# Layer 1 attention in units of two token tiles, its block buffers cleared by transfers

## What was changed

Layer 1's attention is done in units of two tiles: four units, with pieces of 32 KB of 32 by 16 chunks of 64 bytes. Scores, softmax, turning and weighing handle a whole unit at a time, in four banks of PSUM. Queries and keys of tiles 0 to 2 are projected within steps 5 to 7 of the expert loop, their values and tiles 3 to 5 at the ends of steps 5 to 9, and the scores of unit 0 are computed after step 9. Tiles 6 and 7 are projected after unit 0's values are weighed. The block buffers, four of 2,048 KB, are cleared by transfers from a row of zeros on SyncE's queue rather than by GpSimd. The keys lie in a buffer of their own. SyncE reads all queries and values and the keys of units 0 and 1; ScalarE's queue reads the keys of units 2 and 3. One split of weights moves from steps 5 and 6 of the loop to steps 3 and 4.

```diff
+    PG = 2 * P // TG
...
+        EARLY = {5: [0], 6: [1], 7: [2], 8: [3, 4], 9: [5]}
+        psPS = [psS[:, 1, :], psS[:, 2, :]]
+        psPT = [psS[:, 3, :], psT[:, 0, :]]
+        psPV = [psT[:, 1, :], psO[:, :]]
...
+        def keys_in(queue, p):
+            if p >= 2:
+                queue.wait_ge(s1_ps, p - 1)
+            queue.wait_ge(packed_out[p % 2], 16 * (p // 2 + 1))
+            for a in range(TG):
+                queue.dma_start(k_in[a * D1:(a + 1) * D1, p % 2, :, :, :].rearrange("p j n w -> p j (n w)"),
+                                scratch[p, a * PG:(a + 1) * PG, 1].rearrange("j d n -> d j n")).then_inc(k_loaded[p % 2], 16)
...
 # SyncE
-            for t in range(NT):
-                b = t % 2
-                sp.wait_ge(packed_lo, t + 1)
-                sp.dma_start(scratch[t] ..., packed[:, b, :, :] ...).then_inc(packed_out[b], 16)
...
-                for a in range(TG):
...
-                    sp.dma_start(rows[:, :, 2 * H1 * a:2 * H1 * (a + 1)], tok[:, 0].rearrange("j d n -> d j n")) \
-                        .then_inc(qk_in[b], 16)
-                    sp.dma_start(rows[:, :, TG * 2 * H1:QKROW], tok[:, 1].rearrange("j d n -> d j n")) \
-                        .then_inc(qk_in[b], 16)
+            sp.wait_ge(w_lo, 4)
+            clear(0, ZQ[0])
+            clear(1, ZQ[1])
+            write_heads(0)
+            queries_in(0)
+            keys_in(sp, 0)
+            sp.wait_ge(pair_used, 5 * NT)
+            clear(2, ZV[0])
+            write_heads(1)
+            queries_in(1)
+            keys_in(sp, 1)
+            sp.wait_ge(basis_sum, NT)
+            clear(3, ZV[1])
+            values_in(0)
+            write_heads(2)
+            queries_in(2)
+            values_in(1)
+            values_in(2)
+            write_heads(3)
+            queries_in(3)
+            values_in(3)
...
 # GpSimd
-                if t == 2:
-                    pool.wait_ge(w_lo, 7)
-                    g.memset(slot(1, 4)[:, 0:4608], 0.0).then_inc(zeroed, 1)
-                if t == 3:
-                    pool.wait_ge(pv, NGR)
-                    g.memset(pt_region[:, 4096:8192], 0.0).then_inc(zeroed, 1)
...
 # TensorE, in experts0
+                    if j == 1 and t in (5, 6, 7):
+                        queries_and_keys(t - 5)
...
 # TensorE, after the steps (VectorE and ScalarE in like order)
             for t in EXPERTS_LEFT:
-                if t == NT:
-                    qkv(0)
-                    qkv(1)
                 experts0(t)
-            for t in range(NT + 1):
-                head_attention(t)
+                for u in EARLY.get(t, []):
+                    if u >= 3:
+                        queries_and_keys(u)
+                    values(u)
+                if t == NT + 1:
+                    head_scores(0)
+            turn(0)
+            head_scores(1)
+            weigh_values(0)
+            for u in (NT - 2, NT - 1):
+                queries_and_keys(u)
+                values(u)
+            turn(1)
+            head_scores(2)
+            weigh_values(1)
+            turn(2)
+            weigh_values(2)
+            head_scores(3)
+            turn(3)
+            weigh_values(3)
...
 # ScalarE, after the loop
+            turned_high(0)
+            exp1(1)
+            heads_out(0)
+            keys_in(act, 2)
+            packed_high(NT - 2)
+            packed_high(NT - 1)
+            turned_high(1)
+            exp1(2)
+            heads_out(1)
+            turned_high(2)
+            keys_in(act, 3)
```

More of the change, by code:

```diff
@@ L153, in build_program @@
         iota1 = wo_region[:, 3352:3352 + NE]
[L155 to L168, removed]
+        heads_in = wkv_region[:, 0:1536].rearrange("p (b n) -> p b n", b=2)
+        packed = [a.bitcast(BF16).rearrange("p (u n w) -> p u n w", u=2, w=2)
+                  for a in (wq_region[:, 2304:3840], v_region[:, 1664:3200])]
+        ZQ = [slot(1, 3), pt_region[:, 4096:8192]]
+        ZV = [slot(4, 6), pt_region[:, 0:4096]]
+        q_bd, v_bd = ([a.bitcast(BF16).rearrange("p (j n) -> p j n", j=PG) for a in z] for z in (ZQ, ZV))
+        k_in = slot(3, 4)[:, 0:1024].bitcast(BF16).rearrange("p (b j n w) -> p b j n w", b=2, j=PG, w=2)
+        ropeA = slot(3, 4)[:, 1024:1536]
+        ropeB = slot(3, 4)[:, 1536:2048]
+        qkb = k_region[:, 3168:3680]
+        e1 = slot(6, 7)[:, 0:512]
+        pn = slot(6, 7)[:, 512:1024]
+        p1T = wq_region[:, 0:1024].bitcast(BF16).rearrange("p (b w n) -> p b w n", b=2, w=2)
+        m1 = slot(6, 7)[:, 1792:1824]
+        r1 = slot(6, 7)[:, 1824:1856]
+        ssub = wkv_region[:, 1536:2048]
         aT = slot(7, 8).bitcast(BF16).rearrange("p (w k h x) -> p w k h x", w=2, k=KE, h=H1)
-        ytmp = pt_region[:, 2560:2816]
-        gbo = pt_region[:, 2816:3072]
+        gbo = wq_region[:, 1024:1280]
         hc = slot(1, 3)[:, 0:2 * HID].rearrange("p (b n) -> p b n", b=2)
@@ L263, in build_program @@
         down_read = sem("down_read")
-        qkv_ps = sem("qkv_ps")
-        qkv_read = sem("qkv_read")
+        qk_ps = sem("qk_ps")
+        v_ps = sem("v_ps")
+        qk_read = sem("qk_read")
+        v_read = sem("v_read")
         packed_hi = sem("packed_hi")
@@ L268, in build_program @@
         heads_ready = sem("heads_ready")
-        zeroed = sem("zeroed")
+        zeroed = [sem(f"zeroed{n}") for n in range(4)]
         packed_out = [sem(f"packed_out{b}") for b in range(2)]
-        qk_in = [sem(f"qk_in{b}") for b in range(2)]
+        q_in = [sem(f"q_in{b}") for b in range(2)]
+        k_loaded = [sem(f"k_loaded{b}") for b in range(2)]
         v_in = [sem(f"v_in{b}") for b in range(2)]
@@ L343, in build_program, with qk_bank, v_bank @@
                 TAIL.append((NP + 3, None))
+        EARLY = {5: [0], 6: [1], 7: [2], 8: [3, 4], 9: [5]}
+        psPS = [psS[:, 1, :], psS[:, 2, :]]
+        psPT = [psS[:, 3, :], psT[:, 0, :]]
+        psPV = [psT[:, 1, :], psO[:, :]]
+        def qk_bank(u):
+            return psM[:, :]
+        def v_bank(u):
+            return psM[:, 0:E] if u < 3 else psS[:, 0, 0:E]
         RB = [(0, 2), (2, NT)]
@@ new lines, in queries_in @@
+            def queries_in(p):
+                if p < 2:
+                    sp.wait_ge(zeroed[p], 16)
+                else:
+                    sp.wait_ge(s1_ps, p - 1)
+                sp.wait_ge(packed_out[p % 2], 16 * (p // 2 + 1))
+                for a in range(TG):
+                    sp.dma_start(q_bd[p % 2][a * D1:(a + 1) * D1, :, 2 * H1 * a:2 * H1 * (a + 1)],
+                                 scratch[p, a * PG:(a + 1) * PG, 0].rearrange("j d n -> d j n")).then_inc(q_in[p % 2], 16)
@@ new lines, in values_in, with clear @@
+            def values_in(p):
+                if p < 2:
+                    sp.wait_ge(zeroed[2 + p], 16)
+                else:
+                    sp.wait_ge(av_ps, p - 1)
+                tok = scratch[p, :, 2].rearrange("(j o) d n -> d j o n", o=TG)
+                for o in range(TG):
+                    sp.dma_start(v_bd[p % 2][o * D1:(o + 1) * D1, :, 2 * H1 * o:2 * H1 * (o + 1)], tok[:, :, o, :]) \
+                        .then_inc(v_in[p % 2], 16)
+            def clear(n_, blocks):
+                sp.dma_start(blocks, d["zeros"].partition_broadcast(P)).then_inc(zeroed[n_], 16)
@@ L511, in _ @@
                     h_low(2 * NT + t - 3)
-                if t == 2:
-                    pool.wait_ge(w_lo, 7)
-                    g.memset(slot(1, 4)[:, 0:4608], 0.0).then_inc(zeroed, 1)
-                if t == 3:
-                    pool.wait_ge(pv, NGR)
-                    g.memset(pt_region[:, 4096:8192], 0.0).then_inc(zeroed, 1)
[L518 to L521, removed]
+                for u in EARLY.get(t, []):
+                    packed_low(u)
+            for u in (NT - 2, NT - 1):
+                packed_low(u)
             def root(n_):
@@ L683, in packed_high @@
             def packed_high(t):
-                b = t % 2
                 act.wait_ge(heads_ready, t + 1)
[L687 to L724, removed]
+                if t >= 4:
+                    act.wait_ge(packed_out[t // 2 % 2], 16)
@@ new lines, in packed_high, with exp1, turned_high @@
+                s.activation(packed[t // 2 % 2][:, t % 2, :, 0], heads_in[:, t % 2, :], ACT.Copy).then_inc(packed_hi, 1)
+            def exp1(p):
+                act.wait_ge(sub_ready, p + 1)
+                if p >= 1:
+                    act.wait_ge(pn_ready, p)
+                s.activation(e1, ssub, ACT.Exp, scale=SCALE1).then_inc(e1_ready, 1)
+            def turned_high(p):
+                act.wait_ge(p1_T, p + 1)
+                if p >= 2:
+                    act.wait_ge(av_ps, p - 1)
+                s.activation(p1T[:, p % 2, 0, :], psPT[p % 2], ACT.Copy).then_inc(p1_hi, 1)
@@ L726, in _, with heads_out @@
+            def heads_out(p):
+                act.wait_ge(av_ps, p + 1)
+                s.activation(aT[:, 0, :, :, p * D1:(p + 1) * D1],
```

(237 more changed lines are left out.)

77 lines of the change are left out of this document (11 added, 66 removed).

## What the kernel has to compute

```python
# layer 0: attention, then routed experts; then, in layer 1 (h: [1, 1024, 256]):
q = (x @ Wq.T + bq).reshape(B, S, H, D)          # H = 16 heads, D = 16
k = (x @ Wk.T + bk).reshape(B, S, H, D)
v = (x @ Wv.T + bv).reshape(B, S, H, D)
q = _apply_rope(q, cos, sin)
k = _apply_rope(k, cos, sin)
qk = jnp.einsum('bshd,bstd->bsht', q, k) / jnp.sqrt(jnp.float32(D))
att = jax.nn.softmax(qk, axis=-1)                # over the 16 heads t of the same token
out = jnp.einsum('bsht,bstd->bshd', att, v)
out = jnp.swapaxes(out, 1, 2).reshape(B, S, E)
return out @ Wo.T + bo                           # then layer 1's experts
```

## Where the time went without the edit

| | before |
|---|---|
| time, median of three | 800.98 us |
| the profiled execution | 799.3 us |
| its span in the trace | 797.5 us |
| TensorE matmul busy | 635.6 us (80%) |
| VectorE busy | 526.8 us (66%) |
| ScalarE busy | 373.6 us (47%) |
| GpSimd busy | 279.9 us (35%) |
| small transfers of 16 KB on SyncE's queue | 128 |
| small transfers of 16 KB on ScalarE's queue | 64 |
| share of TensorE's full clock, mean | 0.912 |

### Profiler output for the unedited kernel

The page is one execution under the profiler, slowest core; times in us unless marked ns, Lnnn a source line. Parts: engine busy times, 40 slices in busy tenths (PEclk is TensorE's granted clock), DMA queues, the critical chain, the costliest instruction groups (busy, mean ns, idle before and its releaser), DMA issues.

```text
span 797.5 us, 13078 instructions
## 1 busy us (share of the span) xinstructions
PE 635.6 (80%) x4712; PEld 420.4 (53%) x4712; DVE 526.8 (66%) x1261; ACT 373.6 (47%) x851; POOL 279.9 (35%) x242
## 2 busy tenths in 40 slices
PE   3857985778888989999999989869545634669997
PEld 1313433546555656666556558759423423447775
DVE  6776676676868687796887863547825343656665
ACT  2443445565656575665775752425331111264442
POOL 3044764333434444453544521435421110133000
PEclk9999997989999999999999999979866665679999
DMA  9300100000201000000000024000044442000000
GB/s 326 143 1 0 53 5 7 2 1 1 107 1 47 1 1 1 1 1 1 1 1 1 2 83 128 1 1 2 20 66 63 75 74 25 1 0 1 15 14 27
DMA packets 65759, 25.92 MB, mean 33 GB/s; under 512 B 54256, under 2 KB 61728, under 8 KB 65440
## 3 DMA queue, kind: packets, MB, share of 16 engines
q1 hardware_dynamic: 48288, 24.04, 10.8%
q10 hardware_dynamic: 17408, 1.05, 1.4%
HBM read 20.89 MB, written 4.19 MB: 31 GB/s over the span
## 4 chain that ended last, share of the span: by engine, by line
PE 47%; DVE 25%; ACT 9%; SPq 8%; issue 5%; DMA 3%; POOL 3%; ACTq 0%; DVEq 0%
PE psS L1317 21%; PE psO L1317 10%; PE psM L1317 7%; PE psT L1429 5%; SPq L423 4%; SPq L421 4%; DVE negmax L999 3%; DVE pt_region L1009 3%; POOL q_region L458 2%; DVE wkv_region L992 2%; ACT wq_region L644 2%; DMA q_region<-packed_heads 1%; PE psT L1317 1%; DMA packed_heads<-wq_region 1%; PE psT L1683 1%
## 5 line engine op out<-in xcount | busy, mean ns | idle before, releaser
L472 POOL TENSOR_TENSOR wq_region<-wq_region,rinv 128x128 f32<-128x128 f32 (+7 forms) x128 | 146.7, 1146 | 167.5 <-DVE rinv L987 167.5
L1317 PE MATMUL psS<-k_region,q_region 128*128 128x512 bf16 (+5 forms) x896 | 169.3, 324 | 18.1 <-POOL q_region L458 5.3
L1317 PE MATMUL psO<-pt_region,v_region 128*128 128x512 bf16 x432 | 115.1, 384 | 25.4 <-DVE wkv_region L992 25.4
L1317 PEld LDWEIGHTS psS<-k_region,q_region 128*128 128x128 bf16 x896 | 86.0, 101 | 81.1 <-issue 19.0
L633 ACT ACTIVATE pt_region<-psT 128x512 bf16<-128x512 f32 (+3 forms) x192 | 87.2, 490 | 83.2 <-PE psT L1429 82.2
L999 DVE TENSOR_REDUCE negmax<-psS 128x1 f32<-128x128 f32 (+7 forms) x128 | 95.7, 748 | 34.2 <-PE psS L1317 33.5
L644 ACT ACTIVATE wq_region<-psS,negmax 128x128 f32<-128x128 f32 (+7 forms) x128 | 95.0, 742 | 46.8 <-DVE negmax L999 46.0
L1009 DVE TENSOR_TENSOR pt_region<-psT,pt_region 128x512 bf16<-128x512 f32 (+3 forms) x192 | 100.5, 551 | 17.5 <-ACT pt_region L633 16.6
L1429 PE MATMUL psT<-ident,wq_region 128*128 128x128 f32 x576 | 87.5, 279 | 3.9 <-DVE pt_region L1009 3.8
L1317 PEld LDWEIGHTS psO<-pt_region,v_region 128*128 128x128 bf16 x432 | 41.4, 99 | 55.6 <-issue 29.7
L1429 PEld LDWEIGHTS psT<-ident,wq_region 128*128 128x128 f32 x576 | 62.9, 143 | 13.4 <-issue 5.7
(11 more groups left out here) (216 smaller groups left out, 1020.2 us busy)
## 6 DMA issues: line engine op xcount, KB each, us to landing
packed_heads<-wq_region SPq DMA_DIRECT2D x8, 384.0 KB, 2.9
q_region<-in_wq SPq DMA_DIRECT2D x1, 2048.0 KB, 12.8
pt_region<-in_wo SPq DMA_DIRECT2D x4, 512.0 KB, 10.4
q_region<-packed_heads SPq DMA_DIRECT2D x128, 16.0 KB, 2.1
k_region<-in_w SPq DMA_DIRECT2D x2, 792.0 KB, 5.8
pt_region<-in_wmod SPq DMA_DIRECT2D x1, 1536.0 KB, 16.0
x<-in_x SPq DMA_DIRECT2D x2, 512.0 KB, 5.5
q_region<-in_wkv SPq DMA_DIRECT2D x1, 1024.0 KB, 8.1
```

Of the source, the lines that this page charges most:

```text
L472: g.tensor_tensor(probs[:, u % 4, 0:w], probs[:, u % 4, 0:w], rinv[:, u % 4:u % 4 + 1].to_broadcast([P, w]), ALU.mult).then_inc(normed, 1)
L1317: return te.matmul(out_, lhsT=lhsT, rhs=rhs, start=start, stop=stop)
```

## Timing with the edit

Run time went down by 2.9%.

| | before | after |
|---|---|---|
| time, median of four | 801.05 us | 777.87 us |
| lowest to highest | 799.37 to 801.48 | 774.41 to 780.62 |
| span of the profiled execution | 797.5 us | 778.8 us |
| first matmul of layer 1's projection (trace) | 677.13 us | 658.35 us |
| from there to the end | 120.4 us | 120.4 us |

The ratio is 0.9712, with a 95% interval of 0.967 to 0.9754: 23 us faster. The profiled execution of the kernel after took 780.62 us and was the slowest of its four; that of the kernel before, at 799.37 us, was the fastest of its four. So the two traces show 18.7 us of the gain. All of it lies ahead of the projection: 677.13 less 658.35 is 18.8 us.

What follows compares the result with a forecast made beforehand. SyncE's issuing of small transfers bounds the stage: 574.85 + 6 + 31 + 9 + 8 + 5 + 2.4 = 636 us against 669; with 3 us for softmax and 5 for larger pieces, about 25 gained: 776 us, range 763 to 794.

Steps and rivals of the forecast that it cites:

- The price of a piece: On SyncE's queue after the expert loop: 64 query and key pieces at 0.49 us each, 31 us.
- strongest rival: A 32 KB piece costs SyncE twice 0.49 us, both late clears stop the queue 12.8 us each: 808 us; slower given 0.08.
- the 5 us allowed for larger pieces: In the stage before layer 1's projection: pieces of 512 chunks may be slower than those of 256, 5 us.
- The clear: On SyncE's queue ahead of the values: a clear takes 12.8 us at most, 8 counted for the last.
- Three exposed writes of two tiles' heads: On the chain through SyncE's queue: three exposed writes at 3 us each add 9 us.
- the last landing: At the end of the chain through SyncE's queue: the last piece lands after 2.4 us.
- The late start: In the expert loop: products of two tiles and the rest enter a full TensorE, about 6 us.
- The wait for tiles 6 and 7: After the expert loop: the last two tiles' projections start only after unit 0's values are weighed, 5 us.
- The end of the last unit: Just before layer 1's projection: the last unit's softmax is twice as wide, some 3 us more.

## Afterwards

### Why the prediction was right

The main cause is the number of small transfers. Before the change the chain of waits ran through SyncE issuing 128 pieces of 16 KB, one every 0.49 us. After it, 56 pieces of 32 KB lie on the chain, one every 0.53 us where nothing holds them, and the stretch from the write that heads the chain to the last scores fell from 94.1 to 57.2 us. With each piece read as two again and all the rest of the change kept, the kernel took 805.4 us, 0.8% more than before, where the change alone took 778: the whole gain of 23 us was gone, and more. The bytes were the same, so the gain is bound to the count. Not all of the 27 us between these two are the count, though. In the trace 19.3 us are the longer issuing of the first 48 pieces made 96, and 7.4 a write that came to lie directly behind a clear and landed late.

The head start is the second condition. Without the projections inside steps 5 to 7 of the expert loop the kernel took 790.2 us, so 12 us of the 23 were lost again (14.6 by the ratios to the kernel before, timed beside each). The trace shows how: the write that heads the chain came 5.6 us later, and lay behind a clear, which cost another 6.8. The two conditions are not shares of a sum, since each keeps the same queue from standing on the chain. What the wider operations of TensorE and VectorE are worth by themselves no run isolates.

The forecast was 776 us against 777.87 measured: the stage bound by SyncE's issuing, and shorter because fewer pieces are issued. That mechanism was right. That the number came out so close is in part luck. Its terms erred in both directions and cancelled for the most part, and what did not cancel is hidden by the choice of executions: by the two traces the gain was 18.8 us and not the 25 forecast, and only the medians make it 23. The terms:

- The price of a piece (31 us for 64 pieces at 0.49 us) was about right in kind. The forecast had named as its strongest rival that a piece of twice the size costs twice 0.49 us, with both late clears stopping the queue for 12.8 us each, and a kernel of 808 us. A piece cost 0.53 us, so that did not come. (The rival's own terms add up to some 821 us; 808 comes out only if the clears stay at 8 us and the 5 us allowed for larger pieces are kept.) The last eight values run beside the chain, so 56 pieces counted, 29.7 us at 0.53; but the queue stood for 8.2 us more in them, 37.9 in all.
- The clear (8 us, as if it stopped the queue) was mis-stated. It is issued in 0.5 us, and what it costs is that pieces behind it are held: the first eight values took 9.23 us. With the two late clears done by GpSimd they took 5.02 and the stage fell by 5.5 us, though by the ratios the time (772.9 us) could not be told from that of the kernel after.
- Three exposed writes of two tiles' heads (9 us) took 3.5, 4.0 and 5.9, which is 13.4, and the last landing 5.5 instead of 2.4. The forecast priced them at what a write of half the size (2.9) and the last piece (2.34) had taken before. Why they land later is only in part known. The last pieces land while keys from ScalarE's queue are on their way; with those keys on SyncE's queue the last queries landed after 2.29 us. The write of 5.9 us stays open: with the pieces halved the same write took 3.6 us, though the transfer engines' share was higher around it (0.67 against 0.51).
- The late start (6 us) was 12.8: the write that heads the chain is now that of tiles 2 and 3, at 587.64 us, against that of tile 0 at 574.85. The three steps of the loop with a projection take 9.9, 10.9 and 11.0 us, against 8.07 for a step before. TensorE was busy 29.96 of 31.84 us over three such steps, against 24.07 before, so 5.9 us of the 7.8 are its own added matmuls, as forecast, and the rest is idle. That this idleness comes from VectorE, which rotates a tile in line before it takes up the next products, is read off the chain of waits only. The other 5.0 us lie outside these steps; the forecast had no term for the second unit, and not the first, heading the chain.
- The wait for tiles 6 and 7, which are projected only after unit 0's values are weighed (5 us), was nothing: GpSimd had finished their low halves at 629.1 us, and SyncE came to their write at 629.86. The slack was 0.7 us, so a queue much faster than this one would have to wait for them.
- The end of the last unit (3 us) was 5.3: from the last scores to the projection 13.5 us against 8.2, as the operations in it work on two tiles.

By these readings 36.9 us less on the chain, 12.8 more ahead of it and 5.3 more behind it make the 18.8 us that the two traces show.

Moving pieces to another queue was no substitute for having fewer. With the values on ScalarE's queue the kernel took 783.9 us: ScalarE's own operations waited 9.2 us behind the issues, and on SyncE's queue a write then lay directly behind a clear and landed after 12.0 us. With the late keys moved the other way, onto SyncE's, it took 783.1 us. The Trainium skill, in DMA: Bandwidth & Descriptors, under "Issuing engines are not separate DMA queues", says that transfers issued by different engines run on the same 16 engines and interleave, and that issuing from several of them only saves issuing time. The traces agree: with a clear and a write from SyncE's queue on their way, six pieces on ScalarE's took 9.5 us. Issuing time is, however, just what this chain is made of.

### What to carry to other kernels

Where a chain runs through the issue of many small transfers, count them and make each larger before moving them to other queues: at this size the price hangs on their number (0.49 us for 16 KB, 0.53 for 32 KB). When that is done, look at what stands ahead of an urgent transfer in its queue: a large one with no hurry cost 4 us in the issue of eight pieces, and 7 to 8 us in the landing of a write. On a queue that never rests an earlier first item can pay even if the loop in front gets longer, here by 7.8 us over three steps. And when a forecast hits, check its terms one by one against the trace, as here only their sum was right.

### What the runs showed of the hardware

An issue is not free of the load behind it. Eight pieces of 32 KB took SyncE 4.04 to 4.19 us with little in flight and 9.23 us behind a clear of 2,048 KB (10.18 when the same kernel was timed again, 5.02 without the clear). A write of 768 KB directly behind such a clear landed after 10.2, 10.8 and 12.0 us in three variants, against 3.5 to 5.9 in the kernel after, where no clear was just ahead of it.

A clear by GpSimd can hold an operation of VectorE. In the kernel before, GpSimd cleared 4,608 columns from 513.79 us on, for 3.94 us, and a conversion of eight numbers fell into it:

```profile
513.79 3.94 POOL L514 MEMSET q_region<- 128x4608 f32 x1
```

```profile
L1029 DVE CAST small<-small x8: 170/172/3519, 168.9 to 514.2; 128x8 f32<-128x8 uint32 x8
```

The first line is from the timeline of the kernel before, the second from its view by line (shortest, median and longest of eight, in ns): usually 172 ns, and 3,519 ns once, ending at 517.76 us, as the clear did at 517.73. After the change all eight took 170 to 172 ns. The Trainium skill, in SBUF — State Buffer, under "Who interferes with whom", describes the port pair that VectorE and GpSimd share as an exclusive lock, held for a whole instruction; these two rows agree with it. Most operations are not held so. In the variant with two clears given to GpSimd, one of them ran from 581.58 us for 3.52 us, and what VectorE did beneath it took within 0.2 us of its usual time, such as this operation, which takes 0.68 us without a clear too:

```profile
583.50 0.68 DVE L1146 TENSOR_TENSOR k_region<-psM,wo_region 128x512 f32<-128x512 f32 x1
```

No run here isolates what that held-up conversion cost the kernel before.
